# A gated two-level network on eight cores: the two batches go separately from feed-forward to cross-attention, and the stack's first unit runs beside them

### What is the reference?

```python
x = x + tanh(g_xattn[0]) * L0_xattn(layernorm(x), ctx, masks)   # top-32 attention, FiLM, S4D convolution, GELU feed-forward, norm
x = x + tanh(g_ffn[0])   * moe(layernorm(x))
x = x + tanh(g_xattn[1]) * cross(layernorm(x), ctx)
x = x + tanh(g_ffn[1])   * stack(layernorm(x))

def moe(x):                                   # 8 experts, top 2; x is [tokens, 128]
    p = softmax(x @ Wr + br); w = top2(p) / sum(top2(p))
    return sum(w[:, e] * (gelu(x @ W1[e] + b1[e]) @ W2[e] + b2[e]) for e in range(8))   # W1[e] 128 x 512

def cross(x, y):                              # 16 heads of 8, 77 context rows of 96
    q, k, v = x @ wq + bq, y @ wk + bk, y @ wv + bv
    return softmax(q k^T / sqrt(8)) v @ wo + bo

def stack(x):                                 # 6 layers, 16 heads of 64, window 32, rotary tables on normalised q and k
    for i in range(6):
        x = attn(shift(x), Wqkv[i], q_scale[i], k_scale[i], Wo[i]) + x
        x = ffn(shift(x), ...) + x            # norm, 128 -> 2 x 341, a * gelu(gate), -> 128
    return x
```

### Which lines change?

Feed-forward, routing, experts and cross-attention are split into small functions of one batch (and one expert), and every engine calls them in a hand-written order in which the two batches interleave. An expert's matmuls now have 128 columns, of one batch. Batch 0's cross-attention is written between batch 1's experts, and the first unit of the stack (unit 0, batch 0) between the pieces of batch 1's cross-attention; the stack's loop starts at h = 2. Norms have scratch columns of their own. The layers' rotary tables are made in halves, at ten places; those of layers 2 to 5 inside the stack's loop. W1 of the experts moves to the part of the arena that the stack uses for probabilities, and W2 into the buffer of odd layers' weights, so layer 1's weights are loaded after the last expert. The scores of unit 0 wait until batch 1 has left cross-attention. The lists of calls below are, in this order, those of GpSimd, TensorE, ScalarE and VectorE; the last three are cut, and their first calls (feed-forward, routing) follow the same pattern.

```diff
-        U = part(B, D, at=12288)
-        f0 = 14336
+        MW1 = part(NE, FE, at=at_prob)
+        MW2 = WL[:, 1, 0:4096].rearrange("p (e c d) -> p e c d", e=NE, c=4)
...
-            for l in range(2):
-                sp.dma_start(WL[:, l, :], a["w_l1"][l]).then_inc(s_w[l], 16)
+            sp.dma_start(WL[:, 0, :], a["w_l1"][0]).then_inc(s_w[0], 16)
+            sp.wait_ge(P4y.sem, P4y.at("y7", B - 1))
+            sp.dma_start(WL[:, 1, :], a["w_l1"][1]).then_inc(s_w[1], 16)
...
+            def layer_tables(l, x):
+
+                if l >= 2:
+                    pool.wait_ge(V5o.sem, V5o.at("x_out", B - 1))
+                for i in range(2):
+                    col = LC[:, l, L_QK + 2 * x + i:L_QK + 2 * x + i + 1]
+                    ins = pool.tensor_scalar(RT[:, l, x, 2 * i:2 * i + 2, :], rope[:, x, i:i + 2, :], col, None, ALU.mult)
+                ins.then_inc(tables_made, 1)
...
-            pipeline(pool, f0, 4, B, 0)
-            pipeline(pool, route, 4, B, 0)
-            pool.wait_ge(ldc, 16 * N_CONST)
-            for b in range(B):
-                context(b)
-            for l in range(DEPTH):
-                for x in range(2):
-                    for i in range(2):
-                        col = LC[:, l, L_QK + 2 * x + i:L_QK + 2 * x + i + 1]
-                        ins = pool.tensor_scalar(RT[:, l, x, 2 * i:2 * i + 2, :], rope[:, x, i:i + 2, :], col, None, ALU.mult)
-                ins.then_inc(tables_made, 1)
-            after(pool, NG - 1, V4e)
-            pipeline(pool, x1, 5, B, 0)
-            after(pool, B - 1, V5e)
-
...
+            def later_tables(n):
+
+                if n < 2 * (DEPTH - 2):
+                    layer_tables(2 + n // 2, n % 2)
+
+            pool.wait_ge(ldc, 16 * N_CONST)
+            f0_root(0)
+            f0_affine(0)
+            layer_tables(0, 0)
+            f0_root(1)
+            layer_tables(0, 1)
+            f0_affine(1)
+            f0_out_root(0)
+            f0_out_affine(0)
+            route_root(0)
+            f0_out_root(1)
+            f0_out_affine(1)
+            route_root(1)
+            context_spread(0)
+            layer_tables(1, 0)
+            x1_root(0)
+            context_spread(1)
+            x1_probs(0)
+            x1_root(1)
+            x1_out_root(0)
+            layer_tables(1, 1)
+            turned(0, 0, 1)
+            turned(0, 0, 0)
+            x1_probs(1)
+            turned(0, 1, 0)
+            turned(0, 1, 1)
+            x1_out_root(1)
+            probs(0, 1)
+            later_tables(0)
+            probs(0, 2)
+            probs(0, 0)
+            turned(1, 0, 1)
+            probs(0, 3)
+            turned(1, 1, 1)
+            attended_kept(0)
+            later_tables(1)
+            root_of_variance(0)
+            turned(1, 1, 0)
+            turned(1, 0, 0)
+
+            for h in range(2, UNITS + 3):
...
+                if new < 2 * (DEPTH - 2):
+                    later_tables(new)
...
-            def up(g, n, e):
-
-                xt = XTA[:, bass.ts(g, GB), :].rearrange("p b t -> p (b t)")
...
-                    pe.matmul((pA, pB)[c // 2][:, c % 2, 0:GB * T], MW1[:, e, 128 * c:128 * c + 128], xt, start=True, stop=True).then_inc(P4e.sem, P4e.step(f"h{e}{c}"))
...
-            def down(g, n, e):
-
-                pe.wait_ge(A4e.sem, A4e.at(f"g{e}3", n))
-                pe.wait_ge(V4e.sem, V4e.at(f"acc{(e - 2) % NE}", n - (e < 2)))
-                for t in range(GB):
-                    for c in range(4):
-                        ins = pe.matmul(pC[:, e % 2, 128 * t:128 * t + 128], gT[e % 2][:, c, 128 * t:128 * t + 128], MW2[:, e, c, :],
-                                        start=(c == 0), stop=(c == 3))
-                ins.then_inc(P4e.sem, P4e.step(f"y{e}"))
-
...
+            def expert_up(b, e):
+
+                pe.wait_ge(A4r.sem, A4r.at("xT_out", b))
+                pe.wait_ge(A4e.sem, A4e.at(f"g{(e - 2) % NE}", b - (e < 2)))
+                for c in range(4):
+                    ins = pe.matmul(pD[:, e % 2, 128 * c:128 * c + 128], MW1[:, e, 128 * c:128 * c + 128], XTA[:, b, :], start=True, stop=True)
+                ins.then_inc(P4h.sem, P4h.step(f"h{e}"))
+
+            def expert_down(b, e):
+
+                pe.wait_ge(A4e.sem, A4e.at(f"g{e}", b))
+                pe.wait_ge(V4e.sem, V4e.at(f"acc{(e - 1) % NE}", b - (e < 1)))
+                for c in range(4):
+                    ins = pe.matmul(pB[:, 1, 0:D], gT[e % 2][:, c, :], MW2[:, e, c, :], start=(c == 0), stop=(c == 3))
+                ins.then_inc(P4y.sem, P4y.step(f"y{e}"))
 
...
+            def x1_scores(b):
+
+                pe.wait_ge(A5s.sem, A5s.at("q_out", b))
+                pe.wait_ge(G5k.sem, G5k.at("kbd", b))
+                pe.wait_ge(V5o.sem, V5o.at("yb", b - 1))
+                pe.wait_ge(V5s.sem, V5s.at("sub", b - 1))
+                if b == 0:
+                    pe.wait_ge(A3u.sem, A3u.at("gelu", B - 1))
+                    pe.wait_ge(V3c.sem, V3c.at("xt", B - 1))
+                    pe.wait_ge(A5k.sem, A5k.at("v_out", B - 1))
+                else:
+                    pe.wait_ge(A4e.sem, A4e.at("g7", B - 1))
+                for (h, m), p in zip(SPANS, x1_banks(b)):
+                    ins = pe.matmul(p[:, 0:m * S2], dqT, dkb[b][:, h:h + m, :].rearrange("p h s -> p (h s)"), start=True, stop=True)
+                ins.then_inc(P5s.sem, P5s.step("S"))
...
-            pipeline(pe, f0, 4, B, 0)
-            after(pe, B - 1, V3d)
-            for t in range(3):
-                pipeline_step(route, 4, B, t)
-            pe.wait_ge(A4b.sem, A4b.at("xT_out", B - 1))
-            pe.wait_ge(s_mw, 32)
-            up(0, 0, 0)
-            up(0, 0, 1)
-            down(0, 0, 0)
-            for b in range(B):
-                route([None, None, None, (b, b)])
-            after(pe, B - 1, V4d)
-            for e in range(2, NE + 1):
-                if e < 2 + B:
-                    context(e - 2)
-                if e < NE:
-                    up(0, 0, e)
-                down(0, 0, e - 1)
-            after(pe, NG - 1, V4e)
-            pipeline(pe, x1, 5, B, 0)
-            after(pe, B - 1, V5e)
-
             def gate_up(n):
...
 
             def scores(n):
 
+                pe.wait_ge(V5o.sem, V5o.at("x_out", B - 1))
...
+            route_turned(0)
+            route_logits(0)
+            expert_up(0, 0)
+            expert_up(0, 1)
+            expert_up(0, 2)
+            route_weights_turned(0)
+            expert_down(0, 0)
+            route_bias(0)
+            expert_up(0, 3)
+            route_turned(1)
+            expert_down(0, 1)
+            route_logits(1)
+            expert_up(0, 4)
+            expert_down(0, 2)
+            expert_up(0, 5)
+            context(1)
+            expert_down(0, 3)
+            expert_down(0, 4)
+            expert_up(0, 6)
+            route_weights_turned(1)
+            expert_down(0, 5)
+            expert_up(0, 7)
+            expert_down(0, 6)
+            expert_up(1, 0)
+            expert_down(0, 7)
+            route_bias(1)
+            expert_up(1, 1)
+            expert_down(1, 0)
+            expert_up(1, 2)
+            expert_down(1, 1)
+            expert_up(1, 3)
+            expert_down(1, 2)
+            x1_turned(0)
+            expert_up(1, 4)
+            x1_queries(0)
+            expert_down(1, 3)
+            x1_scores(0)
+            expert_up(1, 5)
+            expert_down(1, 4)
+            expert_up(1, 6)
+            expert_up(1, 7)
+            expert_down(1, 5)
+            expert_down(1, 6)
+            expert_down(1, 7)
+            x1_probs_turned(0, 0)
+            x1_probs_turned(0, 1)
+            x1_outputs(0)
+            x1_turned(1)
+            x1_projected(0)
+            x1_queries(1)
+            x1_scores(1)
+            next_turned(0)
+            rows_of(0, 0, 0)
+            rows_of(0, 0, 1)
+            rows_of(0, 1, 1)
+            rows_of(0, 1, 0)
+            x1_probs_turned(1, 1)
+            values(0, 0)
+            x1_probs_turned(1, 0)
+            squares_summed(0)
+            x1_outputs(1)
+            x1_projected(1)
+
+            for h in range(2, UNITS + 3):
...
+            expert_gelu(0, 0)
+            route_exp(0)
+            expert_gelu(0, 1)
...
+            expert_gelu(1, 3)
+            x1_turned_out(0)
+            x1_queries_out(0)
+            expert_gelu(1, 4)
+            expert_gelu(1, 5)
+            expert_gelu(1, 6)
+            x1_exp(0)
+            expert_gelu(1, 7)
+            x1_probs_out(0)
+            x1_attended_out(0)
+            x1_turned_out(1)
+            x1_queries_out(1)
+            x_out_turned(0)
+            squared(0, 0, 0)
+            squared(0, 0, 1)
+            x1_exp(1)
+            squared(0, 1, 0)
+            squared(0, 1, 1)
+            x1_probs_out(1)
+            values_out(0, 0)
+            x1_attended_out(1)
+            values_out(0, 1)
...
+            route_acc(0)
+            expert_acc(0, 0)
```

(206 more changed lines are left out.)

625 lines of the change are left out of this document (251 added, 374 removed).

### Where does the old version spend its time?

The page is one execution under the profiler, slowest core; times in us unless marked ns, Lnnn a source line. Parts: engine busy times, 40 slices in busy tenths (PEclk is TensorE's granted clock), DMA queues, the critical chain, the costliest instruction groups (busy, mean ns, idle before and its releaser), DMA issues.

```text
span 530.2 us, 9989 instructions; the slowest of 8 cores (523.8 to 530.2 us)
## 1 busy us (share of the span) xinstructions
PE 370.2 (70%) x3632; PEld 288.8 (54%) x3632; DVE 315.0 (59%) x790; ACT 259.6 (49%) x720; POOL 191.7 (36%) x195
## 2 busy tenths in 40 slices
PE   0300485454796566578888989898888889898864
PEld 0100461242696245456766767676767677676743
DVE  1889885535112372646767665767576676757622
ACT  1132311032442221237668684959586776858473
POOL 0814311022279220305253452515252624435130
PEclk9999999995799675879999999999999999999967
DMA  4998000000000000000002200500050023000000
GB/s 111 279 343 325 1 1 1 0 1 2 1 1 0 0 1 0 1 2 2 1 1 97 110 1 1 206 1 3 1 205 1 2 66 140 2 1 1 3 1 10
DMA packets 4020, 25.53 MB, mean 48 GB/s; under 512 B 923, under 2 KB 2180, under 8 KB 2820
## 3 DMA queue, kind: packets, MB, share of 16 engines
q1 hardware_dynamic: 3972, 24.89, 13.9%
HBM read 24.76 MB, written 0.13 MB: 47 GB/s over the span
## 4 chain that ended last, share of the span: by engine, by line
PE 43%; issue 14%; DVE 10%; POOL 8%; ACT 6%; POOLq 0%; DVEq 0%; ACTq 0%
PE pA L918 4%; PE pD L1016 4%; DVE arena L1339 4%; PE pD L1009 4%; ACT arena L1125 4%; PE pC L964 4%; POOL arena L645 3%; PE pC L788 3%; POOL arena L640 3%; PE pC L973 2%; PE pC L982 2%; PE pD L895 2%; PE pD L902 2%; DVE mx L1402 2%; PE pA L779 1%
## 5 line engine op out<-in xcount | busy, mean ns | idle before, releaser
L645 POOL TENSOR_TENSOR arena<-arena,rsum 128x512 f32<-128x512 f32 x48 | 49.4, 1039 | 103.2 <-DVE rsum L1418 102.9
L640 POOL TENSOR_TENSOR arena<-arena 128x512 f32<-128x512 f32 x48 | 60.9, 1270 | 27.3 <-DVE arena L1339 27.3
L957 PE MATMUL pC<-xsT,WL 128*128 128x128 f32 x384 | 53.2, 288 | 17.0 <-DVE arena L1339 12.3
L1339 DVE TENSOR_TENSOR arena<-pC,tables 128x1024 f32<-128x1024 f32 x48 | 56.7, 1220 | 11.2 <-ACT arena L1118 11.2
L957 PEld LDWEIGHTS pC<-xsT,WL 128*128 128x128 f32 x384 | 47.2, 197 | 23.8 <-issue 20.1
L1125 ACT ACTIVATE arena<-pA,nm,rq 128x128 f32<-128x128 f32 x96 | 43.0, 473 | 2.4 <-DVE nm L1406 2.4
L1125 ACT ACTIVATE arena<-pB,nm,rq 128x128 f32<-128x128 f32 x96 | 43.3, 495 | 0.0
L850 PE MATMUL pC<-arena 128*16 128x8 f32 x256 | 7.0, 174 | 43.1 <-DVE arena L1444 43.1
L1402 DVE TENSOR_REDUCE mx<-pA 128x4 f32<-128x512 f32 x24 | 16.5, 688 | 28.0 <-PE pB L918 28.0
L168 POOL TENSOR_TENSOR N<-N,minus_half 128x1 f32<-128x1 f32 x14 | 7.7, 550 | 66.8 <-DVE N L161 57.3
L850 PEld LDWEIGHTS pC<-arena 128*16 128x16 f32 x256 | 6.9, 103 | 44.0 <-DVE arena L1444 44.0
(11 more groups left out here) (299 smaller groups left out, 980.5 us busy)
## 6 DMA issues: line engine op xcount, KB each, us to landing
WL<-w_l SPq DMA_DIRECT2D x6, 2624.0 KB, 10.5
arena<-mw SPq DMA_DIRECT2D x2, 2048.0 KB, 21.3
W<-w SPq DMA_DIRECT2D x1, 1540.0 KB
R<-r SPq DMA_DIRECT2D x1, 840.0 KB, 7.5
rope_sb<-rope SPq DMA_DIRECT2D x1, 384.0 KB
B<-l_b SPq DMA_DIRECT2D x1, 384.0 KB
W<-w SPq DMA_DIRECT2D x1, 268.0 KB, 5.9
key_heads_sb<-key_heads SPq DMA_DIRECT2D x1, 256.0 KB
```

Of the source, the lines that this page charges most:

```text
L640: pool.tensor_tensor(r[:, 4 * x + 1 + half, :], r[:, 4 * x + 1 + half, :], r[:, 4 * x + 3 * (1 - half), :], ALU.add).then_inc(done[f"{name ...
L645: pool.tensor_tensor(prob[:, 4 * g:4 * g + 4, :], prob[:, 4 * g:4 * g + 4, :], rsum[:, in_group(g)].unsqueeze(2).to_broadcast([T, 4, T]), ...
L957: ins = pe.matmul(bank[name][:, 128 * c:128 * c + 128], weight(n, W_QKV + x * INNER + 512 * half + 128 * c, 128), xsT[:], start=True, stop ...
L1339: dve.tensor_tensor(out_, src, tab, ALU.mult).then_inc(done[f"{name}m{b}"], 1)
```

### What were the times without the change?

| | us |
|---|---|
| time, median of 3 runs | 531.15 (530.1 to 542.84) |
| the profiled execution | 531.98 |
| its span on the slowest core | 530.2 |
| TensorE busy | 370.2 (70%) |
| VectorE busy | 315.0 (59%) |
| ScalarE busy | 259.6 (49%) |
| GpSimd busy | 191.7 (36%) |
| cores, shortest and longest span | 523.8, 530.2 |

### What did the forecast say?

Between feed-forward and stack, waits inside one batch's chain and both batches having to leave each stage bound the kernel. Unit 0's scores at 191 instead of 227.4 gain 36 us, less 2 for stalls: 531 - 34 = 497 us, range 487 to 511.

### Did it help?

Run time went down by 4.8%.

The changed kernel takes 504.96 us (median of 4 runs, 504.29 to 505.28), the kernel before 530.62 us (529.35 to 542.84). The ratio is 0.9522, 95% interval [0.9499, 0.9546]: 25.7 us or 4.8% faster. On another occasion beside a run of the experiments the changed kernel took 505.48 us, ratio 0.9556 [0.9506, 0.9606].

The account below looks back on a forecast made before the run.

Parts of the forecast that it names:

- the three things that were said to leave the path: Before the stack: the wait behind GpSimd's rotary tables, waiting before and in the experts, and cross-attention time not overlapped; 36 us together.
- The tables on GpSimd: Cross-attention's first norm: its root waits behind GpSimd's 21.60 us run of rotary tables; spreading them removes the 6.2 us gap.
- Experts start near 125 and end near 161: Experts: batch 0 leaves feed-forward at 120.7 and routes at once, so they end near 161 us, not 168.9.
- Batch 1's cross-attention, 30 us with unit 0 laid between: After the experts: half the 32.8 us stage plus latencies and unit 0's interleaved work, about 30 us, to 191.
- The start of the sum: From batch 0 leaving feed-forward at 120.7 to unit 0's scores at 227.4: 107 us before; scores now at 191.
- The stack unchanged: From unit 0's scores on: no change; later tables use GpSimd slack and layer 1's late weights land before unit 2.
- the 2 us that had been taken off for stalls: In-order engine queues: stalls expected to take 2 us off the 36 us gain.
- The rival: Woven stretch: hand-woven orders block each other, it still takes 107 us, time stays near 531; within 2% given 0.05.

### Why was the prediction right, and where its sum was off?

The direction and the range (487 to 511 us) held, and the three things that were said to leave the path did leave it; the sum was 8.3 us too large (34 us forecast, 25.7 measured).

**Main cause of the measured outcome.** Most of the gain comes from running unit 0, the first unit of the stack, beside batch 1's cross-attention. With that alone undone the changed kernel took 525.9 us instead of 505.0: 21.0 us, where the whole change is worth 25.7. In the traces unit 0's scores begin 2.5 us after batch 1 leaves cross-attention, where they began 21.6 us after it; with the overlap undone it is 24.3 us, so some 2.7 of the 21.0 us come with the new order of unit 0's calls, which the undoing left in place. The overlap needs batch 0 to be through its cross-attention early. That alone gains nothing: without unit 0's overlap the kernel took 525.9 us with batch 0's cross-attention between the experts and 524.3 us with it behind them, pipelined with batch 1's. Nor does unit 0's overlap reach the result alone: with batch 0's cross-attention behind the experts and ahead of all of batch 1's, the kernel took 519.6 us. Both together are worth 18.8 us (524.3 against 505.5).

The clock is a small part of it. Unit 0's first 16 row matmuls took 3.64 us before, near the lower clock, and take 2.02 us beside the other batch's work. But it then waits 2.09 us for VectorE ahead of the next 16, where it waited 0.61 and 0.36 us, since VectorE takes the halves in another order, and shares the engines with batch 1: from the first row matmul to the first of the values it is 10.0 us where it was 7.5, with 1.1 us of batch 1's matmuls in it. Unit 0 got slower by being laid there, and pays off because it is hidden.

**The tables on GpSimd** were said to be a gap of 6.2 us that goes. With the tables alone spread out, 2.3 us of the gap stayed, the norm's own latency, and of the 3.9 us that went, 2.8 were left at unit 0's scores (527.6 us, one run, against 529.9 or more). Right mechanism, a smaller size.

**Experts start near 125 and end near 161, with "about 28 us" of TensorE work and batch 0's scores and some table loads laid between.** This is the step that failed. The 28 us are the busy time of the stretch from 141 to 169, and the first experts' matmuls lie ahead of it: the experts' matmuls alone take 35.8 us of TensorE before (19.35 with W1, 16.43 with W2) and 36.4 us after. The 8 us between 28 and the 36 that the forecast gave the stretch were thus used up by the experts themselves, and what was laid between came on top. Measured, as means of the cores, the stretch took 42.8 us (122.05 to 164.85), and with batch 0's cross-attention taken out of it 37.8 us. Counted from batch 0's leaving feed-forward, the experts' end was forecast 40.3 us later and came 46.0 us later (164.85 - 118.9), the first expert starting 1.1 us sooner than forecast; without the cross-attention between them it came 40.9 us later. So 5.1 of the 5.7 us are the price of laying it there. That 40.9 is so near the forecast is luck, as the forecast had left 8 us of work out and had given them to something else.

The rows divide the 5.1 us, though no run did: 2.2 us of score matmuls on TensorE (151.73 to 153.97), and 2.50 us in which TensorE waited for the last expert's GELU, because ScalarE loaded the exponential's table at 157.84, ran the exponential at 159.13 and loaded the GELU's back at 160.38.

**Batch 1's cross-attention, 30 us with unit 0 laid between.** The 30 us were put at half of a 32.8 us stage and the rest without rows. Measured 32.1 us from the last accumulation to unit 0's scores (164.85 to 197.0), 2.1 us more. In it TensorE's scores of batch 1 took 4.5 us (172.12 to 176.60) against 2.2 for batch 0's in the middle of the experts, at a clock of 0.64 against 0.99 in their stretches; and TensorE waited 2.09 us for VectorE between unit 0's row matmuls.

**The start of the sum.** Both ends were read on the slowest core of the profile before, where the way from batch 0's leaving feed-forward to unit 0's scores took 106.7 us; the mean of the cores is 105.3 (224.4 - 119.1). That alone is 1.4 us of forecast gain which wasn't there.

**The stack unchanged.** Nearly: from unit 0's scores to the last unit's 273.5 us against 272.6, 0.9 us given back. With the tables alone spread out it was 272.7, so the later tables are not the reason; what is stays open. Layer 1's late weights were issued at 164.16 and landed 9.6 us later, long before unit 2, as forecast.

Together 5.7 + 2.1 + 1.4 + 0.9 us, less the 2 us that had been taken off for stalls, are 8.1 of the 8.3 us.

**The rival**, in-order queues that block each other until nothing is gained, was the right kind of worry and far too strong: where the two batches are woven, the longest waits of TensorE that the rows show are the 2.50 us behind ScalarE and the 2.09 us behind VectorE.

### What carries over to other kernels?

Where a stage is a chain of short dependent steps, the gain lies in putting other work under the chain, even if the hidden work itself gets slower by it: here unit 0's rows took 10.0 us instead of 7.5, and 19 us of waiting behind batch 1 went. When the length of a stage is taken from a stretch of a profile, the stretch has to hold the whole stage; here the first 8.2 us of the experts' matmuls lay ahead of it. Laying work between matmuls of a stage in which TensorE is already full isn't free; count its TensorE time and its table switches in full (5.1 us here), and count it as the price of the later overlap that it permits. A hand-written order has to let each engine take the pieces in the order in which the engine ahead makes them, or waits appear (2.09 us where it was 0.61 and 0.36). Undoing one overlap at a time measures it only if the rest is put back in the form that it had before, here a pipelined cross-attention and not a serial one. And landmarks are better read as means over the cores than on the slowest core of each profile, when those are two different cores.

### What did the runs show of the hardware?

The same 16 float32 matmuls of 128 columns took 3.75 us in the stretch whose granted clock was 0.57 (unit 0 alone, behind cross-attention) and 2.02 us in the one with 0.89 (beside it); before the slow ones TensorE had been busy 15.8 of 29.1 us, in pieces between waits, before the fast ones 10.2 of 12.3 us. The Trainium skill (TensorE: Matmul & The Clock Gate, What's actually happening) says that the default state is throttled to 1.2 GHz and that activity releases it; the traces agree.

In the rows of the exponential between the last GELUs a switch of ScalarE's table cost 1.28 us and no more: the load began 0.02 us after the GELU before it (156.68 + 1.14 to 157.84), and the exponential 0.01 us after the load (159.13). The Trainium skill (ScalarE: Activation LUTs, What ACT_TABLE_LOAD costs) states about 1283 ns for the load and 1380 ns more for a drain. The load agrees; a drain is not in these rows, and the measurement decides.
